# Down chains inside the gate and up iterations, and a narrower low product, in a fused token-selection, attention and expert kernel

## The diff under test

Down chains 0 to 5 are issued in iterations 3 to 5, two in each, behind the iteration's gate and up chunks; 6 and 7 are in iteration 6, and 8 to 11 behind it. The two transposes of a head pair stand next to each other between an iteration's two chunks and write banks 3 and 2. The tile p has four slots in place of two. Chunks 8 to 11 use the bank pairs in the order 1, 0, 0, 1. The products of a down chain that have h_lo as their stationary side take 192 columns of w_down in place of 256. VectorE combines the six early chains in iterations 4 to 6.

```diff
-        p_v = sb("p", [128, 2 * HU * KEEP])
+        p_v = sb("p", [128, 4 * HU * KEEP])
...
+        def pair_of(c):
+            return GU0 + 2 * ([0, 1] * 4 + [1, 0, 0, 1])[c]
...
-            def transpose_p(g, u):
+            def transpose_p(g, u, ranked):
                 wait(pe, S["pnm"], g, UNITS, u + 1)
-                if u > 0:
-                    wait(pe, S["pte"], g, UNITS, u)
+                if u == 0 and ranked:
+                    wait(pe, S["f_idx"], g + 1, 1, 1)
+                if u % 2 == 0 and u > 0:
+                    k = u // 2
+                    wait(pe, S["oev_a" if k % 2 else "oev_d"], g, OC // 2, (k + 1) // 2)
+                if u % 2 == 1 and u > 1:
+                    wait(pe, S["pte"], g, UNITS, u - 1)
                 for b in range(GB):
-                    last = mm(ps[0:KEEP, 2, b * KEEP:(b + 1) * KEEP], p[:, u % 2, b, :], ident[0:KEEP, 0:KEEP],
+                    last = mm(ps[0:KEEP, 3 - u % 2, b * KEEP:(b + 1) * KEEP], p[:, u % 4, b, :], ident[0:KEEP, 0:KEEP],
...
             def gate_up(g, c, projected):
...
-                if c >= 2:
+                if c == 8 or c == 10:
+                    wait(pe, S["hts"], g, HC, c)
+                elif c == 9 or c == 11:
+                    wait(pe, S["comb"], g, CS, c - 7)
+                elif c >= 2:
                     wait(pe, S["hts"], g, HC, c - 1)
...
-                    dst = bank(GU0 + 2 * (c % 2) + up, 128, TOK)
+                    dst = bank(pair_of(c) + up, 128, TOK)
...
             def down(g, n):
                 e, t = divmod(n, NT)
-                if n in (0, 2):
-                    wait(pe, S["hts"], g, HC, HC - 1 + n // 2)
+                if n % 2 == 0 and n < 8:
+                    wait(pe, S["hts"], g, HC, (7, 9, 11, 12)[n // 2])
...
-                if n >= 4:
+                if n >= 8:
                     wait(pe, S["comb"], g, CS, n - 3)
...
-                    cols = 2 * D if hs is h_hi else 256
+                    cols = 2 * D if hs is h_hi else D
...
+                    if ffn:
+                        gate_up(g + -1, 2 * k, attn) if k < PH else down(g + -1, 6)
                     if attn and k >= 1:
-                        transpose_p(g, 2 * k - 2)
+                        transpose_p(g, 2 * k - 2, nxt)
+                        transpose_p(g, 2 * k - 1, nxt)
                     if ffn:
-                        gate_up(g + -1, 2 * k, attn) if k < PH else down(g + -1, 0)
-                        if k == PH:
-                            down(g + -1, 1)
+                        gate_up(g + -1, 2 * k + 1, attn) if k < PH else down(g + -1, 7)
+                        if 3 <= k < PH:
+                            down(g + -1, 2 * k - 6)
+                            down(g + -1, 2 * k - 5)
                     if attn and k >= 1:
-                        transpose_p(g, 2 * k - 1)
-                    if ffn:
-                        gate_up(g + -1, 2 * k + 1, attn) if k < PH else down(g + -1, 2)
-                        if k == PH:
-                            down(g + -1, 3)
-                    if attn and k >= 1:
-                        weigh_v(g, k - 1, nxt)
+                        weigh_v(g, k - 1)
...
             def exponentials(g, u):
-                if u >= 2:
-                    wait(act, S["t_pe"], g, UNITS, u - 1)
+                if u >= 4:
+                    wait(act, S["t_pe"], g, UNITS, u - 3)
...
-                    if attn and k >= 1:
-                        copy_pT(g, 2 * k - 2)
                     if attn and k < PH:
                         exponentials(g, 2 * k)
                     if ffn and k < PH:
                         tanh_gate(g + -1, 2 * k)
                     if attn and k >= 1:
+                        copy_pT(g, 2 * k - 2)
                         copy_pT(g, 2 * k - 1)
...
+                    if ffn and k >= 4:
+                        combine(g + -1, 2 * k - 8)
+                        combine(g + -1, 2 * k - 7)
```

More of the change, by code:

```diff
@@ L153, in audio_tower_kernel @@
         vt = sb("vt", [TT, NT, INNER])
-        p_v = sb("p", [128, 2 * HU * KEEP])
-        p = p_v[0:KEEP, :].rearrange("q (r a n) -> q r a n", r=2, a=HU)
+        p_v = sb("p", [128, 4 * HU * KEEP])
+        p = p_v[0:KEEP, :].rearrange("q (r a n) -> q r a n", r=4, a=HU)
         rjunk = p_v[0:TT, 0:2 * D].rearrange("q (r d) -> q r d", r=2)
@@ L426, in scores, with weigh_v @@
                 last.then_inc(S["s_pe"], 1)
-            def transpose_p(g, u):
+            def transpose_p(g, u, ranked):
                 wait(pe, S["pnm"], g, UNITS, u + 1)
-                if u > 0:
-                    wait(pe, S["pte"], g, UNITS, u)
+                if u == 0 and ranked:
[5 more added lines that the diff above has]
+                    wait(pe, S["pte"], g, UNITS, u - 1)
                 for b in range(GB):
-                    last = mm(ps[0:KEEP, 2, b * KEEP:(b + 1) * KEEP], p[:, u % 2, b, :], ident[0:KEEP, 0:KEEP],
+                    last = mm(ps[0:KEEP, 3 - u % 2, b * KEEP:(b + 1) * KEEP], p[:, u % 4, b, :], ident[0:KEEP, 0:KEEP],
                               start=True, stop=True, is_transpose=True)
                 last.then_inc(S["t_pe"], 1)
-            def weigh_v(g, k, ranked=False):
+            def weigh_v(g, k):
                 wait(pe, S["pte"], g, UNITS, 2 * k + 2)
@@ L441, in weigh_v @@
                     wait(pe, S["ld_v"], g, 16 * V_MOVES, 16 * V_MOVES)
[L442 to L446, removed]
                 for b in range(GB):
@@ L535, in step @@
                 if ffn:
-                    for n in range(4, CS):
+                    for n in range(8, CS):
                         down(g + -1, n)
@@ L608, in exponentials @@
                 wait(act, S["snmx"], g, PH, u // 2 + 1)
-                if u >= 2:
-                    wait(act, S["t_pe"], g, UNITS, u - 1)
+                if u >= 4:
+                    wait(act, S["t_pe"], g, UNITS, u - 3)
                 for b in range(GB):
-                    af(p[:, u % 2, b, :], ps[0:KEEP, u % 2, b * KEEP:(b + 1) * KEEP], ACT.Exp, scale=-1.0,
+                    af(p[:, u % 4, b, :], ps[0:KEEP, u % 2, b * KEEP:(b + 1) * KEEP], ACT.Exp, scale=-1.0,
                        bias=nmx[:, u // 2 % 2, u % 2, b:b + 1], accum_out=psum[:, u % 4, b:b + 1]).then_inc(S["sexp"], 1)
@@ L618, in copy_pT @@
                     wait(act, S["pv_pe"], g, PH, u // 2)
-                af(pT[:, u % 2, :, :], bank(2, KEEP, HU * KEEP).rearrange("q (a n) -> q a n", a=HU),
+                af(pT[:, u % 2, :, :], bank(3 - u % 2, KEEP, HU * KEEP).rearrange("q (a n) -> q a n", a=HU),
                    ACT.Copy).then_inc(S["pte"], 1)
@@ L625, in tanh_gate @@
                     wait(act, S["h_los"], g, HC, c - 3)
-                af(th[:, c % 4, :], bank(GU0 + 2 * (c % 2), 128, TOK), ACT.Tanh, scale=0.5).then_inc(S["tanhs"], 1)
+                af(th[:, c % 4, :], bank(pair_of(c), 128, TOK), ACT.Tanh, scale=0.5).then_inc(S["tanhs"], 1)
             def high_hidden(g, c):
@@ L835, in normalise_weights @@
                 wait(dve, S["srec"], g, UNITS, u + 1)
-                v.tensor_tensor(p[:, u % 2, :, :], p[:, u % 2, :, :],
+                v.tensor_tensor(p[:, u % 4, :, :], p[:, u % 4, :, :],
                                 rsum[:, u % 4, :].unsqueeze(2).to_broadcast([KEEP, HU, KEEP]),
@@ L843, in gated @@
                 t = th[:, c % 4, :]
-                v.scalar_tensor_tensor(out=t, in0=t, scalar=1.0, in1=bank(GU0 + 2 * (c % 2), 128, TOK), op0=ALU.add,
+                v.scalar_tensor_tensor(out=t, in0=t, scalar=1.0, in1=bank(pair_of(c), 128, TOK), op0=ALU.add,
                                        op1=ALU.mult).then_inc(S["silus"], 1)
@@ L850, in hidden @@
                 v.scalar_tensor_tensor(out=th[:, c % 4, :], in0=th[:, c % 4, :], scalar=0.5,
-                                       in1=bank(GU0 + 2 * (c % 2) + 1, 128, TOK),
+                                       in1=bank(pair_of(c) + 1, 128, TOK),
                                        op0=ALU.mult, op1=ALU.mult).then_inc(S["hts"], 1)
@@ L861, in combine @@
                 if n == 0:
+                    wait(dve, S["st_out"], g, 16 * OUT_MOVES, 0)
+                if n == NT:
                     wait(dve, S["cws"], g, 1, 1)
-                    wait(dve, S["st_out"], g, 16 * OUT_MOVES, 0)
                 wait(dve, S["dn_pe"], g, CS, n + 1)
@@ L946, in step @@
                 if ffn:
-                    for n in range(4):
+                    for n in (6, 7):
                         combine(g + -1, n)
@@ L952, in step @@
                     features_low(xT, (1, 2), S["xev_a"], g + 1, S["xev_d"])
-                if ffn:
-                    for n in range(4, 7):
-                        combine(g + -1, n)
                 if nxt2:
@@ L958, in step @@
                 if ffn:
-                    for n in range(7, 10):
+                    for n in (8, 9):
                         combine(g + -1, n)
@@ L963, in step @@
                 if ffn:
```

(2 more changed lines are left out.)

## The computation

```python
dots = einsum('bhnd,bhmd->bhnm', q, k) * 64 ** -0.5
attn = softmax(dots)
h = h + einsum('bhnm,bhmd->bhnd', attn, v).reshape(B, N, 768) @ w_out + b_out
y = layernorm(h)
_expert = lambda x, gw, uw, dw: silu(x @ gw) * (x @ uw) @ dw     # 192 -> 384 -> 192
shared_out = _expert(y, shared_gate, shared_up, shared_down)
combined = sum(combine_w[e] * _expert(y, routed_gate[e], routed_up[e], routed_down[e]) for e in range(3))
out = h + shared_out + combined
```

## Where the time went without the edit

| what | value |
|---|---|
| median of 3 runs | 2249.6 us (2247.67 to 2249.67) |
| profiled execution, its own time | 2250.85 us |
| its span in the profile | 2249.1 us |
| granted TensorE clock, mean | 0.985 |
| PE busy | 2173.3 us, 97% of the span |
| PEld (weight load) busy | 2074.5 us, 92% |
| DVE busy | 1669.8 us, 74% |
| ACT busy | 1318.8 us, 59% |
| POOL busy | 791.8 us, 35% |

### Its profile

One profiled execution on the slowest core, in us unless ns is written; L12 is line 12 of the kernel. 1 busy time (PEld: TensorE's weight loads), 2 busy tenths in 40 slices (PEclk: granted clock), 3 DMA queues, 4 the chain that ended last, 5 costly groups with the idle time before them and its releaser, 6 DMA issues.

```text
span 2249.1 us, 59543 instructions
## 1 busy us (share of the span) xinstructions
PE 2173.3 (97%) x18560; PEld 2074.5 (92%) x18560; DVE 1669.8 (74%) x5326; ACT 1318.8 (59%) x5147; POOL 791.8 (35%) x1189
## 2 busy tenths in 40 slices
PE   3699999999999999999999999999999999999997
PEld 2599999999999999999999999999999999999997
DVE  4477777777777777777777777777777877777765
ACT  2675556665556665556665556665556665556662
POOL 2433334333333333334333333333334333333323
PEclk9599999999999999999999999999999999999998
DMA  4211110011110011110011110011110011110000
GB/s 116 76 32 37 36 31 22 19 35 35 35 31 23 17 35 35 35 31 21 19 35 35 35 32 22 19 34 35 35 31 21 20 35 35 35 31 22 17 21 10
DMA packets 60803, 72.25 MB, mean 32 GB/s; under 512 B 14820, under 2 KB 46820, under 8 KB 60760
## 3 DMA queue, kind: packets, MB, share of 16 engines
q1 hardware_dynamic: 51544, 63.02, 10.3%
q0 software_dynamic: 9216, 8.69, 1.6%
HBM read 28.78 MB, written 8.55 MB: 17 GB/s over the span
## 4 chain that ended last, share of the span: by engine, by line
PE 94%; DMA 2%; issue 1%; POOL 1%; ACT 1%; DVE 1%; SPq 0%; POOLq 0%; DVEq 0%; ACTq 0%
PE ps L473 27%; PE ps L491 15%; PE ps L402 14%; PE ps L504 8%; PE ps L405 8%; PE ps L425 6%; PE ps L433 6%; PE ps L450 6%; PE ps L365 2%; DMA h<-in_x_dram,idx 1%; PE ps L347 1%; PE ps L357 0%; DMA th<-n_L_ffn_routed_gate_dram 0%; POOL h L1086 0%; ACT p L612 0%
## 5 line engine op out<-in xcount | busy, mean ns | idle before, releaser
L1146 POOL TENSOR_TENSOR h_lo<-th,h_hi 128x348 fp32r<-128x348 f32 x384 | 357.0, 947 | 463.7 <-ACT h_hi L631 462.8
L473 PE MATMUL ps<-yT,w_hi 128*128 128x348 f32 x1536 | 496.5, 324 | 0.0
L612 ACT ACTIVATE p<-ps,nmx 87x87 f32<-87x87 f32 x1536 | 487.0, 335 | 9.6 <-DVE nmx L828 9.6
L473 PE MATMUL ps<-yT,w_rest 128*128 128x348 f32 x1536 | 370.5, 323 | 0.0
L491 PE MATMUL ps<-w_down,h_hi 128*116 128x384 f32 x1152 | 331.3, 343 | 0.0
L612 ACT ACTIVATION_READ_ACCUMULATOR p<-ps,nmx 87x1 f32 x1536 | 319.8, 208 | 0.0
L1086 POOL DMA_INDIRECT h<-in_x_dram,idx x96 | 126.3, 1316 | 478.4 <-issue 430.0
L473 PEld LDWEIGHTS ps<-yT,w_hi 128*128 128x128 f32 x1536 | 292.9, 191 | 0.0
L473 PE MATMUL ps<-yT,w_lo 128*128 128x348 f32 x768 | 277.8, 362 | 5.9 <-DVE th L850 4.0
L473 PEld LDWEIGHTS ps<-yT,w_rest 128*128 128x128 f32 x1536 | 270.0, 189 | 0.0
L491 PE MATMUL ps<-w_down,h_lo 128*116 128x256 f32 x1152 | 261.0, 281 | 0.0
(11 more groups left out here) (118 smaller groups left out, 4559.0 us busy)
## 6 DMA issues: line engine op xcount, KB each, us to landing
v<-vt SPq DMA_DIRECT2D x64, 240.0 KB
xt<-in_x_dram SPq DMA_DIRECT2D x32, 336.0 KB
v<-vt SPq DMA_DIRECT2D x64, 144.0 KB
out_dram<-acc SPq DMA_DIRECT2D x32, 252.0 KB
v<-vt SPq DMA_DIRECT2D x64, 48.0 KB
v<-vt SPq DMA_DIRECT2D x64, 39.0 KB
v<-vt SPq DMA_DIRECT2D x64, 30.0 KB
h<-in_x_dram,idx POOLq DMA_INDIRECT x96, 4.0
```

Of the source, the lines that this page charges most:

```text
L473: last = mm(dst, w[:, c0:c0 + 128], yT[:, xk, :], start=(k == 0), stop=(k == 4))
L612: af(p[:, u % 2, b, :], ps[0:KEEP, u % 2, b * KEEP:(b + 1) * KEEP], ACT.Exp, scale=-1.0, bias=nmx[:, u // 2 % 2, u % 2, b:b + 1], accum_ou ...
L1146: q.tensor_tensor(h_lo[:, c, :], th[:, c % 4, :], h_hi[:, c, :].bitcast(F32), ALU.subtract).then_inc(S["h_los"], 1)
```

## Forecast, written ahead of the run

The prediction took TensorE to bound the kernel, busy for all 31.40 us of 31.40 in the score and gate/up stretch. It summed 2250 + 238 (width) - 8 (schedule) = 2480 us, with a range of 2285 to 2500 us.

## On the chip

New time over old: 1.083, so slower.

The changed kernel takes 2434.2 us (median of 4 runs, 2427.7 to 2443.9), against 2249.2 us before. The ratio is 1.083, with a 95% interval of 1.080 to 1.086: slower by 8%, some 185 us.

A forecast was written before the change was run, and what follows sets the result against it.

The forecast's parts named there:

- Width: h_lo products in `down`, 256 to 192 columns: 1152 at the float32 rate, 0.207 us more each, plus 238 us.
- the nearest row of the same shape: Output projection, plain float32 128*116 by 128x192: 18 products in 5.85 us, two passes each, 0.325 us a product.
- a doubt read from the code: h_lo products before compute 64 columns the result can do without; doubted that a narrow product keeps the single-pass rate.
- The other side: Down chains: rate a column stays, 0.028 us saved per narrow product, 33 us in all, near 2209 us; chance of faster 0.22.
- Schedule: Six down chains moved into iterations 3 to 5, paired transposes, four p slots: only idle time removed, minus 8 us.
- such waits: New waits on the banks shared with the down chains, taking some of the idle-time gain back; no separate size given.
- the 21 us of idle time: TensorE idle, 14.9 us before the transposes and 5.9 us before the gate chains: at most about 21 us to gain.

## Review

### Why the prediction came out near the time with its reasons wrong

**What was measured.** The change made the kernel slower by 185 us, 2434.2 us against 2249.2 us. The forecast was 2480 us, in a range of 2285 to 2500 us, so the number and the side came out. Its main step did not, and that the number came out is luck: a loss of 238 us that does not exist stood in for one of 197 us that the forecast had as a gain of 8.

**Width: wrong.** The forecast put all of the loss, plus 238 us, on the h_lo products of 192 columns, which it priced at the rate of plain float32 (0.325 us). With this one edit on the kernel before, the time fell from 2249.6 to 2237.7 us. A float32r product of 192 columns stays a single pass: the next product started 0.093 us after it. The step that failed was to take the nearest row of the same shape, though of another type, together with a doubt read from the code, for evidence on the rate.

**The other side: right on the product, wrong on the sum.** The forecast had it that the narrow product, keeping its rate, saves 0.028 us and 33 us in all. The narrow product itself did save 0.026 us (0.093 us to the next start in place of 0.119), but the 384-column products between came 0.014 us later than before (0.188 in place of 0.174), and 12 us were left. By the Trainium skill (TensorE: Matmul & The Clock Gate, LDWEIGHTS (loading the stationary operand)) a weight load takes the number of its columns over 1.2 in nanoseconds, and by its Back-to-back issue gap a full-clock stream is spaced by loads and matmuls both. An estimate from that page is 116 / 1.2 = 97 ns for a load here, more than the 192 / 2.4 = 80 ns in which the columns could pass. The trace agrees in part: shorter matmuls did not shorten the stream by as much, but the narrow product's own 93 ns lie a little under that load. No run here changed the load, so why the wide products came later stays open.

**Schedule: wrong side.** The forecast gave the moved down chains, the pairing and the four slots minus 8 us, as TensorE was busy all the time and had little to win. Against the kernel with the narrow product alone (2237.7 us), these parts cost 197 us. Busy on average said that there was nothing to gain; it said nothing about what the new waits could cost. The forecast named such waits, but let them take back only a part of the 21 us of idle time that it counted as the most to be gained, although ScalarE with 28.47 of 31.40 us and VectorE with 26.34 left them little room.

**Main cause.** In iterations 4 and 5 the first gate and up chunk (8, 10) was given the bank pair of the chunk just before it. That pair is freed by VectorE's gating, which stands in its program behind the row maximum, which waits for the scores that TensorE has issued just ahead of the chunk. So 64 times TensorE stood still for some 2 us, 125.7 us in all. Behind 35 of 62 such waits on the chain of waits the clock also fell to its lower level, 1.2 in place of 2.4 GHz, for a part or the whole of the following chunk, which then took 2.15 to 3.27 us in place of 1.87; all dips together cost 40 us. By the Trainium skill (TensorE: Matmul & The Clock Gate, What's actually happening) the clock follows how busy the array has been, and the trace agrees: in one stretch TensorE was busy for 1.35 of 3.30 us, and then was granted 0.52. But 27 waits as long left the clock at 1.00. With only the gating of chunks 7 and 9 put ahead of the row maximum the kernel took 2299.1 us: 135 us back, the wait down to 4.7 us, the mean clock from 0.964 up to 0.986, PE busy down by 40.0 us.

**Second cause.** The paired transposes need bank 3, where the product with v still lies until it has been copied; in iterations 3 and 5 VectorE does that, also behind the row maximum. With the down chains late as before, but kept pairing, slots and ScalarE's new order (both transposes copied between the exponentials of a head pair), the kernel took 2289.3 us, 52 us over the narrow product alone, with 47.2 us of waits on that copy. With the copy ahead of the row maximum it took 2259.1 us. The 21 us that remain lie in iterations 3 to 5, from the first one on in which the copy was moved: TensorE's second gate chunk waits for the gating and the next scores for the exponentials, both of which follow the row maximum. That the row maximum comes late behind the copy is the likely cause; it was not shown apart from ScalarE's new order.

**The sum.** Minus 12 us for the width, plus 52 us for pairing, slots and ScalarE's order, plus 145 us for the early down chains with their bank order (2434.2 - 2289.3) make 185 us. The parts aren't independent: one half of the bank 3 wait was hidden behind the gate wait until that was taken away. And mending both orders in the full change gained 1 us more only (2298.0 us), since then the early down chains waited 40.6 us for the gating of the iteration's even chunk, which comes behind that iteration's softmax.

### What to carry to other kernels

When work on a saturated engine is moved, follow each new wait to the instruction that releases it, and then back through the releasing engine's own program: if a step there waits for what the saturated engine has just issued, the wait is a full round trip, whatever the busy shares say. Try to drain a shared bank ahead of a reduction that has to wait anyway, and look at what follows the reduction: here the gating put first gave back 135 us, while the copy put first took away a wait of 47 us and gained 30. Where no row shows a rate that decides the sum, give both sides real weight, and price the scheduling terms with the same care as the arithmetic.

### What the runs showed of the hardware

A float32r product with 192 moving columns and 116 stationary ones keeps its single pass, while plain float32 of that shape takes two and 0.325 us. From its start to the next start it took 0.093 us, against 0.119 us with 256 columns, but the 384-column products next to it came 0.188 us apart in place of 0.174. So cutting a quarter of the columns of one half of the products shortened a chain of eight by 4% only (6.77 in place of 7.04 us). A stall of 2 us could be enough for the granted clock to be 0.52 over the next 3.2 us (a gate chunk of 3.23 us against 1.87 us). This followed 35 of 62 stalls of the same kind, wholly or in part, and taking the stalls away gave back 40 us of busy time beside 121 us of waits.
